# Two-layer graph network: degrees from a ones matmul, row checks from a column of h, all of x resident, orders rewritten

## What was changed

- Own degrees: GpSimd's adding of bytes (`sum_own_edges`, `fold_own_edges`) goes; TensorE multiplies the byte columns with a matrix of ones (`count_own`, 64 matmuls).
- Row checks: `sum_row_edges` goes from GpSimd; h gets a constant column, so the tile products have 257 columns and the last is the count of ones.
- All 8 chunks of x have a place of their own; the loads alternate, one chunk of x, one half.
- The first list has 8 blocks instead of 16, and releases 2 gathers instead of 3. The first gather goes into a fourth row slot.
- The low parts of layer 0's h go from GpSimd to VectorE; a few small list steps (`mark`, `digits`) go to GpSimd.
- Of the 68 warm-up matmuls in and after the head none stays; 60 of 128 columns stand at the very start.
- The orders of all engines are new; ScalarE's zero counts of halves 4 to 7 come after the head.

```diff
-UNITS = ((0,), (1,), (2, 3), (4, 5), (6,), (7,))
+UNITS = ((0,), (1,), (2,), (3,), (4,), (5,), (6,), (7,))
-LISTS = ((0, 16), (16, FAR_BLOCKS))
+LISTS = ((0, 8), (8, FAR_BLOCKS))
-RELEASED = (3, SEL_TILES)
+RELEASED = (2, SEL_TILES)
+SLOTS = (3, 1, 2, 0, 3, 1)
...
         def _(sp):
-                if c >= X_SLOTS:
-                    sp.wait_ge(low0_ready, c - X_SLOTS + 1)
...
+            for c in range(1, CHUNKS):
+                load_x(c)
+                load_half(c - 1)
+            load_half(HALVES - 1)
...
         def _(pe):
+            def count_own(c):
+                pe.wait_ge(ones_done, c + 1)
+                for b in range(c * X_CHUNK, (c + 1) * X_CHUNK):
+                    for half in range(2):
+                        last = nc.tensor.matmul(count_banks[half][:, 0:HALF_COLS], edge_ones[:], col8[:, b, half * HALF_COLS:(half + 1) * HALF_COLS],
+                                                start=b == 0, stop=b == BLOCKS - 1)
...
+            keep_warm(60)
+            count_own(0)
+            count_own(1)
+            head_products(0, 0)
+            head_products(0, 1)
...
+            positions(1)
+            head_products(7, 0)
+            head_products(CHUNKS - 1, 1)
+            count_reached()
             list_nodes(1)
...
+            layer1_products(1)
+            turn_sums(5)
+            layer1_products(2)
+            layer1_products(3)
+            w_product(10)
+            for i in range(4, 10):
+                layer1_products(i)
+            sum_flags()
+            layer1_products(10)
...
         def _(act):
+            normalise0(7)
+            high_copy0(7)
+            copy_counts()
+            copy_head()
             half_zeros(4)
             half_zeros(5)
+            copy_transposed(0)
             half_zeros(6)
-            copy_head()
             half_zeros(7)
             row_zeros(0)
...
         # VectorE, the end of the head
+            low_part0(5)
+            statistics0(7)
+            radicands0(7)
             half_ones(6)
+            scales0(7)
             low_part0(6)
-            find(16, 28)
-            mark(1)
+            find(1)
             half_ones(7)
+            rank(1)
+            low_part0(7)
             place(1)
+            low_hots(1)
             copy_head()
             row_ones(0)
             indices(1)
...
         def _(pool):
+            mark(0)
+            digits(0)
             gather(0)
-            sum_own_edges(1)
-            low_parts0(7)
+            mark(1)
             gather(1)
-            sum_own_edges(2)
-            sum_own_edges(3)
+            add_bias_head(0)
+            digits(1)
             gather(2)
```

More of the change, by code:

```diff
@@ L50 @@
 S_UNSCALE = 1.0 / (H_SCALE * A_UNIT)
-BYTE_UNIT = 4.0
+LOW_AT = D + 2
 EPS = 1e-5
@@ L306, in _, with keep_warm, head_products @@
         def _(pe):
[L307 to L313, removed]
+            def keep_warm(count):
+                for _ in range(count):
+                    nc.tensor.matmul(bank[7][:, 0:P], edge_ones[:], edge_ones[:], start=True, stop=True)
+            def count_own(c):
[4 more added lines that the diff above has]
+                                                start=b == 0, stop=b == BLOCKS - 1)
+                if c == CHUNKS - 1:
+                    last.then_inc(own_counted, 1)
+            def head_products(c, part):
+                if part == 0:
+                    pe.wait_ge(ones_done, c + 1)
+                    pe.wait_ge(high0_ready, c + 1)
+                else:
+                    pe.wait_ge(low0_ready, c + 1)
+                for b in range(c * X_CHUNK, (c + 1) * X_CHUNK):
+                    for q in range(2):
                         for half in range(2):
-                            last = nc.tensor.matmul(head_banks[q][half][:, 0:HALF_COLS], hsplit[:, b, part, q * P:(q + 1) * P],
+                            at = part * LOW_AT + q * P
+                            last = nc.tensor.matmul(head_banks[q][half][:, 0:HALF_COLS], hsplit[:, b, at:at + P],
                                                     col8[:, b, half * HALF_COLS:(half + 1) * HALF_COLS],
                                                     start=b == 0 and part == 0, stop=b == BLOCKS - 1 and part == 1)
-                if b == BLOCKS - 1:
+                if c == CHUNKS - 1 and part == 1:
                     last.then_inc(head_done, 1)
@@ L347, in transpose_rows, with sel_products @@
                 last.then_inc(transposed, 1)
[L349 to L363, removed]
+            def sel_products(j, part):
+                if part == 0:
+                    if j == 0:
+                        pe.wait_ge(head_sums_act, 2)
+                    elif j == 1:
+                        pe.wait_ge(w_read, OWN_TILES)
+                    else:
+                        pe.wait_ge(sel_sums_ready, j - 1)
+                    pe.wait_ge(t_read[0], j + 1)
+                    pe.wait_ge(t_read[1], j + 1)
+                for b in range(part * X_CHUNK, (part + 1) * X_CHUNK):
+                    high = (bank[j % 2][:, 0:D + 1], hsplit[:, b, 0:D + 1])
+                    low = (bank[j % 2][:, 0:D], hsplit[:, b, LOW_AT:LOW_AT + D])
+                    for i, (sums_out, h) in enumerate((high, low) if b < BLOCKS - 1 else (low, high)):
+                        last = nc.tensor.matmul(sums_out, sel8[:, j % 3, b // 4, :, b % 4], h,
+                                                start=b == 0 and i == 0, stop=b == BLOCKS - 1 and i == 1)
+                if part == CHUNKS - 1:
+                    last.then_inc(products_done, 1)
             def turn_sums(j):
                 pe.wait_ge(sel_sums_ready, j + 1)
-                if j > 0:
+                if j == 0:
+                    pe.wait_ge(index_ready, len(LISTS))
+                else:
                     pe.wait_ge(turned_read, j)
@@ L419, in layer1_products, with sum_flags @@
                     last.then_inc(layer1_done, 1)
-            def keep_warm(count):
-                for _ in range(count):
-                    nc.tensor.matmul(bank[5][:, 0:D], hsplit[:, 0, 0, 0:P], hsplit[:, 0, 0, :], start=True, stop=True)
+            def sum_flags():
+                pe.wait_ge(bad_counted, 1)
+                nc.tensor.matmul(flag_ps, ones[:, 0:1], verdict[:], start=True, stop=True).then_inc(flag_summed, 1)
             def w1_product(i):
@@ L432, in w1_product @@
                 last.then_inc(w1_done, 1)
+            pe.wait_ge(ones_set, 1)
+            keep_warm(60)
             pe.wait_ge(consts, 1)
[L435 to L443, removed]
+            count_own(0)
@@ new lines, in _ @@
+            count_own(1)
+            head_products(0, 0)
+            head_products(0, 1)
+            head_products(1, 0)
+            head_products(1, 1)
+            head_products(2, 0)
+            positions(0)
+            head_products(2, 1)
+            head_products(3, 0)
+            head_products(3, 1)
+            list_nodes(0)
+            for i in range(2, 5):
+                count_own(i)
+            head_products(4, 0)
+            head_products(4, 1)
+            count_own(5)
@@ L444, in _ @@
+            head_products(5, 0)
+            head_products(5, 1)
+            head_products(6, 0)
+            head_products(6, 1)
+            count_own(6)
+            count_own(7)
+            positions(1)
+            head_products(7, 0)
+            head_products(CHUNKS - 1, 1)
+            count_reached()
             list_nodes(1)
-            count_reached()
-            for t in range(HEAD):
-                w_product(t)
+            for i in range(0, 3):
+                w_product(i)
@@ L465, in _ @@
-            layer1_products(HEAD + 4)
-            keep_warm(12)
-            layer1_products(HEAD + 5)
-            keep_warm(4)
-            for i in range(OWN_TILES):
+            w_product(3)
+            for part in range(0, 4):
+                sel_products(0, part)
+            w_product(4)
+            sel_products(0, 4)
+            sel_products(0, 5)
+            transpose_rows(1)
+            sel_products(0, 6)
+            sel_products(0, 7)
+            sel_products(1, 0)
+            head_degrees()
@@ new lines, in _ @@
+            for part in range(1, 4):
+                sel_products(1, part)
+            turn_sums(0)
+            sel_products(1, 4)
+            sel_products(1, 5)
+            transpose_rows(2)
+            sel_products(1, 6)
+            sel_products(1, 7)
+            sel_products(2, 0)
+            w_product(5)
+            for part in range(1, 4):
+                sel_products(2, part)
+            transpose_rows(3)
+            for part in range(4, 7):
+                sel_products(2, part)
@@ new lines, in _ @@
+            turn_sums(1)
+            sel_products(2, 7)
+            for part in range(0, 4):
+                sel_products(3, part)
+            transpose_rows(4)
+            for part in range(4, 7):
+                sel_products(3, part)
+            layer1_products(0)
+            turn_sums(2)
```

(130 more changed lines are left out.)

543 lines of the change are left out of this document (265 added, 278 removed).

## What the kernel has to compute

```python
h = jnp.maximum(_layernorm(x, axis=-1), 0.0)          # x is 4096 x 256
x = x + (adj @ (h @ W0) + b)                          # 8 heads of 32 columns, side by side
h = jnp.maximum(_layernorm(x, axis=-1), 0.0)
A_ = adj + eye(4096)
d = rsqrt(A_.sum(axis=1))
x = x + relu((A_ * d[:, None] * d[None, :]) @ h @ W1) # adj is 0/1 with few ones, hub nodes first
```

## Where the time went without the edit

| what | us |
|---|---|
| median of 3 runs (lowest to highest) | 162.92 (162.5 to 164.07) |
| profiled execution | 162.17 |
| its span, slowest core | 160.4 |
| spans of the 8 cores | 157.6 to 160.4 |
| busy: TensorE, VectorE, ScalarE, GpSimd | 124.8, 104.0, 87.5, 74.6 |
| first and last start of a head product (L315) | 15.1, 66.7 |

### Its profile

How to read it: one execution, slowest core, us unless ns; L and a number is a source line. 1 busy time by engine, 2 the same in 40 slices (tenths; PEclk the granted TensorE clock), 3 DMA queues, 4 the chain that set the end, 5 groups by cost and what they waited for, 6 DMA issues and landing times.

```text
span 160.4 us, 2511 instructions; the slowest of 8 cores (157.6 to 160.4 us)
## 1 busy us (share of the span) xinstructions
PE 124.8 (78%) x917; PEld 98.3 (61%) x917; DVE 104.0 (65%) x223; ACT 87.5 (55%) x140; POOL 74.6 (47%) x88
## 2 busy tenths in 40 slices
PE   0009990997795489996978449999999998999970
PEld 0007880786684267874867337878788887774550
DVE  0456987979999997265983951846815547675540
ACT  3199159979582991299257046831953807031240
POOL 8207205505626429349978877994076521100000
PEclk9999999699999556999999965999999999999997
DMA  4999997999997998907919899981000000000012
GB/s 108 264 313 305 328 313 270 272 273 279 337 279 155 383 335 267 363 10 243 325 55 291 319 315 286 286 306 67 0 0 2 4 0 0 4 0 0 2 70 75
DMA packets 4449, 30.10 MB, mean 188 GB/s; under 512 B 464, under 2 KB 1360, under 8 KB 2640
## 3 DMA queue, kind: packets, MB, share of 16 engines
q1 hardware_dynamic: 3568, 14.94, 30.8%
q0 software_dynamic: 864, 14.94, 27.9%
HBM read 29.36 MB, written 0.52 MB: 186 GB/s over the span
## 4 chain that ended last, share of the span: by engine, by line
PE 38%; DVE 24%; DMA 15%; POOL 7%; ACT 6%; issue 5%; SPq 2%; DVEq 0%; POOLq 0%
PE bank L358 16%; DMA x_ring<-x_in 10%; PE bank L315 6%; DMA stage<-bundles_in 5%; PE bank L416 5%; PE bank L388 4%; POOL x L1134 4%; DVE arena L714 3%; DVE inv L687 3%; PE bank L431 2%; PE bank L346 2%; POOL arena L1098 2%; DVE bn L698 2%; DVE newton L685 1%; POOL hsplit L1085 1%
## 5 line engine op out<-in xcount | busy, mean ns | idle before, releaser
L358 PE MATMUL bank<-hsplit,arena 128*128 128x256 f16 x384 | 47.0, 277 | 3.1 <-DVE arena L791 3.1
L358 PEld LDWEIGHTS bank<-hsplit,arena 128*128 128x128 fp8e5 x384 | 38.0, 100 | 10.2 <-issue 2.2
L315 PE MATMUL bank<-arena,hsplit 128*128 128x272 fp8e5 x256 | 36.1, 307 | 7.6 <-POOL hsplit L1085 4.5
L534 ACT ACTIVATE zero_out<-stage 128x2176 fp8e5<-128x2176 f32 (+1 forms) x14 | 37.8, 2698 | 0.5
L315 PEld LDWEIGHTS bank<-arena,hsplit 128*128 128x128 f16 x256 | 27.3, 109 | 15.5 <-issue 8.4
L714 DVE TENSOR_SCALAR arena<-stage 128x2176 fp8e5<-128x2176 f32 (+1 forms) x14 | 29.2, 2082 | 3.7 <-DMA stage<-bundles_in 3.4
L1085 POOL TENSOR_TENSOR hsplit<-x_ring,hsplit 128x1024 f16<-128x1024 f32 x7 | 15.5, 2218 | 27.9 <-ACT hsplit L529 27.9
L524 ACT ACTIVATE x_ring<-x_ring,shift,inv 128x256 f32<-128x256 f32 x32 | 16.6, 590 | 7.4 <-DVE shift L690 7.4
L423 PE MATMUL bank<-hsplit 128*128 128x256 f16 x68 | 10.1, 307 | 11.7 <-ACT hsplit L529 11.7
L423 PEld LDWEIGHTS bank<-hsplit 128*128 128x128 f16 x68 | 7.4, 109 | 13.6 <-issue 11.7
L1126 POOL DMA_INDIRECT stage<-rows_in,index x6 | 7.4, 1231 | 14.4 <-DVE arena L714 4.9
(11 more groups left out here) (126 smaller groups left out, 163.8 us busy)
## 6 DMA issues: line engine op xcount, KB each, us to landing
stage<-bundles_in SPq DMA_DIRECT2D x8, 1088.0 KB, 14.5
x_ring<-x_in SPq DMA_DIRECT2D x8, 512.0 KB, 11.1
x<-x_head_in SPq DMA_DIRECT2D x1, 640.0 KB, 21.0
w<-w_in SPq DMA_DIRECT2D x2, 256.0 KB, 16.6
out<-x SPq DMA_DIRECT2D x1, 256.0 KB, 2.1
out<-x SPq DMA_DIRECT2D x2, 128.0 KB, 3.0
bias<-b_in SPq DMA_DIRECT2D x1, 128.0 KB, 18.6
stage<-rows_in,index POOLq DMA_INDIRECT x6, 13.3
```

The source lines that it names most:

```text
L315: last = nc.tensor.matmul(head_banks[q][half][:, 0:HALF_COLS], hsplit[:, b, part, q * P:(q + 1) * P], col8[:, b, half * HALF_COLS:(half + ...
L358: last = nc.tensor.matmul(bank[j % 2][:, 0:D], sel8[:, j % 3, b // 4, :, b % 4], hsplit[:, b, part, :], start=b == 0 and part == 0, stop=b ...
L534: nc.scalar.activation(zero_out[:, 0:values.shape[1]], values, ACT.Exp, scale=ZERO_SCALE, accum_out=count, saturate=False).then_inc(zeros_ ...
```

## Forecast, written ahead of the run

Until about 67 us a handover between loads, VectorE, GpSimd's low parts and TensorE was taken as the bound, later TensorE nearly alone. 162.9 less 6 (head), 4 (middle) and 2 (tail) gave 151 us, range 144 to 158.

## On the chip

New time over old: 0.8917, so faster.

| | before | after |
|---|---|---|
| median, us (4 runs each) | 163.3 | 147.5 (144.86 to 149.41) |
| ratio of undisturbed runs, 95% interval | 1 | 0.8917 [0.8805, 0.9029] |
| span of the 8 cores, us | 157.6 to 160.4 | 140.7 to 144.6 |

Two of the four runs after (148.64 and 149.41 us) were disturbed ones; the ratio goes by the other two, 146.35 and 144.86 us. By the ratio the change is worth 17.7 us of 163.3.

A forecast was written before the change was run, and what follows sets the result against it.

The forecast's parts named there:

- Low parts off GpSimd shorten the head, as tiny VectorE operations swell beside them: Head: VectorE takes seven more low parts, 8.5 us, but sheds about 9 us of swelling and some list work.
- the three swellings that the forecast named: Head, VectorE: a 4-column operation averaging 970 ns against 160, and two list operations of 3.3 and 2.2 us.
- TensorE's own work is near being the limit of the head; 61 us instead of 67: Head: TensorE idled only 7.6 us before head products, cannot end the head much before 59 us; 6 us saved.
- four partners of a handover: Head, until about 67 us: loads, VectorE, GpSimd's low parts and TensorE hand over in turn.
- 64 ones matmuls cost about 9 us, and 52 warm-up matmuls of 8.0 us go: Head, TensorE: gains 64 ones matmuls, about 9 us, and loses 52 warm-up matmuls of 8.0 us.
- The wait of 4.6 us for turned sums hangs on folding and bias additions; with the 3.1 us wait and the lower clock 4 us saved: Behind the head: folding goes, bias additions come earlier; with the 3.1 us wait and clock of 0.79, 4 us saved.
- 2 us in the tail: Tail: sixteen warm-ups (1.8 us) go and first-half layer products cover the last tile's chain; 2 us saved.
- The sum, 151 us: Whole kernel: 162.9 less 6 (head), 4 (middle) and 2 (tail) gives 151 us.
- the middle: Stretch behind the head, with TensorE's waits of 4.6 and 3.1 us and its lower clock; 4 us saved.
- The other side, 8 us of waiting for rows because zero counts come later: Later gathers and second list held back, TensorE waits some 8 us, clock falls: 166 us; slower by over 1%: 0.05.

## Review

### Why it got faster, and where the prediction was right or wrong

**The main cause** is that GpSimd's counting of ones no longer stands ahead of work that VectorE and TensorE wait for. Putting the counting back into the changed kernel, in its old place ahead of five bias additions and with no result made from its sums, took it from a ratio of 0.8917 to 0.9585, 10.9 us of the 17.7 gained. Taking it out of the kernel before, with every order kept, gave 5.7 us. It acts in two ways. Behind the head, the folding of the counts holds back the bias additions (until 70.3 us with it); TensorE waits 5.0 us for a bank that is free only once the first tile's x has its bias, and its granted clock was 0.77 in the stretch of 70 to 85 us, where without the counting it worked all 15.0 us at 1.00. In the head of the kernel before, VectorE operations swelled beside it to 3.4 and 3.3 us (0.16 and 0.23 us without it), and the last head product started at 66.7 us instead of 61.0; how much of that the swelling made is not shown. Part of the 10.9 us belongs to the place and not to the counting: from the starts of the bias additions, 65.95 us in that place without the counting and 70.28 us with it, an estimate gives 4.3 us to the counting and some 2 us to the place. The place alone was not tried.

**The second cause** is the stream of loads. With ring waits and old load order put back together, the changed kernel lost 6.7 us; the DMA engines moved 3 GB/s from 30 to 35 us, the last head product started 5.4 us later and the first tile product 9.0 us later. In the kernel before, room for all of x alone gave 1.8 us. The losses of 10.9 and 6.7 us aren't added up: they share the step from head to tiles.

Point by point:

- *Low parts off GpSimd shorten the head, as tiny VectorE operations swell beside them.* This step failed, and that the head still came out near the forecast is luck. The swelling is real: with the low parts back on GpSimd two 4-column operations took 582 and 475 ns instead of 169 and 156. But that kernel was no slower (ratio 0.8815), and the kernel before with all low parts on VectorE gained 0.8 us. Two of the three swellings that the forecast named were not beside low parts at all: the 4-column operation (970 ns on average through one of 3.39 us) and the list operation of 3.3 us ended as additions of the counting ended. Without the counting the kernel before had its last head product at 61.0 us; with all low parts on VectorE it was 65.0. The Trainium skill ("GPSIMD Engine Reference", Specifications) has GpSimd's SBUF interfaces shared with VectorE, with contention for VectorE instructions in a two-port mode or with two SBUF inputs. The trace agrees as far as it goes: the statistics, with one input, stayed at 690 ns, while an operation with two inputs swelled to 475 ns. The one that swelled to 582 ns has a single input, and whether it ran in a two-port mode no run here shows.
- *TensorE's own work is near being the limit of the head; 61 us instead of 67.* The end was nearly met (58.9 us on core 5, 7.8 us saved instead of 6), the limit was another one. With 56 of 64 ones matmuls left out the head ended 5.5 us earlier and the time stayed (ratio 0.8866): the first gathered rows, which landed at 61.0 us on the slowest core (63.1 us in the changed kernel), set the next step. In the changed kernel the loads ran at 323 to 337 GB/s from 20 to 40 us; the Trainium skill ("HBM Reference", Specifications (TRN2)) puts a core's share at about 358 GB/s when both cores of a pair stream, so little is left. The forecast had loads as one of four partners of a handover, and gave their new order and the resident x no term of its own.
- *64 ones matmuls cost about 9 us, and 52 warm-up matmuls of 8.0 us go.* Right in size (10.0 us busy), and with 56 of the 64 left out no time was gained.
- *The wait of 4.6 us for turned sums hangs on folding and bias additions; with the 3.1 us wait and the lower clock 4 us saved.* The chain exists, but only 2.4 of the 4.6 us and 0.4 of the 3.1 us went when the counting alone was left out of the kernel before; 2.2 and 2.7 us stayed. With the counting back in the changed kernel the wait for turned sums was 0.7 us, and the long one, 5.0 us, was for the bank that the first tile's bias holds. So the mechanism was right in that folding holds back bias additions, and partly wrong in what waits for them. The term was mis-sized: from first to last tile product it went from 67.1 to 55.4 us. Of these 11.7 us, four layer-1 tiles of 0.86 us (3.4 us) only moved behind the tiles, so 8.3 us were saved. Taking out the counting alone gave 5.2 us of that stretch. The new orders are what is left to explain the rest; they weren't put back alone, so this is argued and not shown.
- *2 us in the tail.* Last tile product to first W1 product went from 9.4 to 11.9 us; without the four layer-1 tiles (3.4 us) and the one W0 product (0.9 us) that moved there it is 7.6, so 1.8 us: right in size.
- *The sum, 151 us.* 147.5 us was measured. The forecast gain of 12 us was too small by some 4 to 6. On core 5 the head gave 1.8 us more than forecast and the middle 4.3 us more. The step from head to tiles, to which the forecast had given nothing, went from 8.6 to 7.2 us, but 1.0 us of that is a W0 product that only moved behind the first tile products.
- *The other side, 8 us of waiting for rows because zero counts come later.* It didn't happen: the waits for rows behind the head were two, 1.2 us together (one of 3.7 us on the slowest core, for the first rows, which are held by the DMA engines). A later gather did wait 4.6 us for a zero count, and TensorE did not notice.

What stays open: room for all of x and no counting together made 10.1 us in the kernel before. The other 7 to 8 us come from new orders, the new order of loads, first list of 8 blocks, more row slots and warm-ups in some mixture that no run took apart.

### What to carry to other kernels

An engine at 47% of the span can still be the one that costs most, if it does low-priority work in fixed order ahead of something that the busiest engine needs: look at what stands behind such work in its queue, not at its share. Parts of a change need not add up. Taking the counting out of the old orders gave 5.7 us; putting it back into the new ones, with the old place of the bias additions, cost 10.9 us, as a new reuse of a bank had made TensorE wait for the first bias addition. When an operation swells beside another engine, look in both timelines which instruction stands beside it, since the mean of a group doesn't say, and ask who waits for it before giving it a price.

### What was not expected of the hardware

A 4-column VectorE operation took 582 ns on average beside GpSimd's low parts, and the kernel lost nothing. Three loads that wait for low parts emptied all DMA engines: 3 GB/s over 5 us, between stretches of 258 and 256 GB/s. And 56 of 64 ones matmuls could be left out, which made TensorE's busy time from 7 to 62 us 4.3 us shorter (44.29 to 39.99 us on core 5), without any change of the time beyond its interval, in a kernel where TensorE is busy 85% of the span. A VectorE operation on 4 columns took 3.39 us in the kernel before and ended at 50.91 us, as the addition on GpSimd beside it ended at 50.88 us; without that addition it took 0.16 us.
